# 16-head attention: the row maximum as a repeated column, masked keys overwritten, and a loop over batches written out

### Which function is being tuned?

```python
x = layernorm(features, gm, bm); lat = layernorm(latents, gl, bl)
kv_input = concatenate([x, lat], axis=1)                    # 512 keys a batch
kv_mask = concatenate([masks, ones((b, q_len), bool)], axis=1)[:, None, None, :]
q = heads(lat @ Wq) * SCALE; k = heads(kv_input @ Wk); v = heads(kv_input @ Wv)
sim = einsum('bhqd,bhfd->bhqf', q, k)
sim = sim - stop_gradient(max(sim, axis=-1, keepdims=True))
sim = where(kv_mask, sim, -inf)
out = einsum('bhqf,bhfd->bhqd', softmax(sim, axis=-1), v)
return heads_joined(out) @ Wo
```

### What was edited?

- `nmax`, the negated row maximum, is stored in bfloat16, and `spread_max`, the diagonal and the ones are gone. The products that subtract the maximum take the column of `nmax`, repeated 128 times, as the stationary operand and the identity as the moving one: four products of 256 columns a half step in place of two of 512.
- The mask row is gone from the row scores. VectorE overwrites, once a batch, the masked context rows of the key and value input (both halves) with a latent's row; the projections of keys and context values wait for that. The bias of masked keys in the exponential stays.
- The three turns of the loop are written out as straight code on the four engines.
- Before the steps, the value projection of the first latent tile moves up to second place.

```diff
-        m.diag = sb("diag", [P, 2, 512], BF16)
-        m.nmax = sb("nmax", [P, 2, I, 2])
+        m.nmax = sb("nmax", [P, 2, I, 2], BF16)
...
-        BEFORE = [("q", 0, 0), ("k", 0, 0), ("k", 0, 1)] + [("v", 0, a, 0) for a in range(KT - 1)]
+        BEFORE = [("q", 0, 0), ("v", 0, I, 0), ("k", 0, 0), ("k", 0, 1)] + [("v", 0, a, 0) for a in range(I)]
...
                 elif kind == "k":
+                    pe.wait_ge(s.keys_ready, it + (b + 1))
...
-                    pe.matmul(bank_rm[h][:, :], m.q2h[r, p % 4, i * P:(i + 1) * P], m.k2h[r, p % 2, :], start=True, stop=False)
-                for h in range(2):
-                    r = slice(DH2 * h, DH2 * h + DH2)
-                    ins = pe.matmul(bank_rm[h][:, 0:S], m.first_row[r, :], m.maskrow[r, :], start=False, stop=True)
+                    ins = pe.matmul(bank_rm[h][:, :], m.q2h[r, p % 4, i * P:(i + 1) * P], m.k2h[r, p % 2, :], start=True, stop=True)
...
                 if half == 0:
-                    pe.wait_ge(s.c_D_ready, it * PAIRS + (2 * p + 2))
+                    pe.wait_ge(s.c_max_done, it * PAIRS + (2 * p + 2))
                 for h in range(2):
-                    less = m.diag[:, p % 2, h * S:(h + 1) * S].unsqueeze(1).to_broadcast([P, 2, S])
-                    ins = pe.matmul(pair[h][:, :].rearrange("p (k c) -> p k c", k=2), m.onesb[:, :], less, start=False, stop=True)
+                    o = pair[h][:, :].rearrange("p (k i c) -> p k i c", k=2, i=I)
+                    for i in range(I):
+                        less = m.nmax[:, p % 2, i, h:h + 1].to_broadcast([P, P])
+                        ins = pe.matmul(o[:, :, i, :], less, m.identb[:, :].unsqueeze(1).to_broadcast([P, 2, P]), start=False, stop=(i == I - 1))
...
-            with pe.Fori(0, B - 1) as it:
+            for it in range(B - 1):
...
-            def spread_max(it, p, i):
-
-                dve.wait_ge(s.c_max_done, it * PAIRS + (2 * p + i + 1))
-                dst = m.diag[:, p % 2, :].rearrange("p (h i c) -> p h i c", h=2, i=I)[:, :, i, :]
-                dve.tensor_tensor(dst, m.identb[:, :].unsqueeze(1).to_broadcast([P, 2, P]), wide(m.nmax[:, p % 2, i, :], P), ALU.mult)\
-                    .then_inc(s.c_D_ready, 1)
...
+            def valid_keys(b):
+
+                dve.wait_ge(s.lat_lo, b + 1)
+                for kv in (m.kvTh, m.kvTl):
+                    ins = dve.copy_predicated(kv[:, b, 0:S], m.masked[:, b, :], kv[:, b, S:S + 1].to_broadcast([P, S]))
+                ins.then_inc(s.keys_ready, 1)
```

More of the change, by code:

```diff
@@ L145, in build @@
         m.causal = sb("causal", [P, W0], BF16)
-        m.onesb = sb("onesb", [P, P], BF16)
-        m.first_row = sb("first_row", [P, P], BF16)
         m.zero16 = sb("zero16", [M_ROWS, S])
@@ L164, in build @@
         m.mask_col8 = sb("mask_col8", [P, B, I], U8)
-        m.maskb = sb("maskb", [P, B, S], BF16)
-        m.maskrow = sb("maskrow", [P, S], BF16)
+        m.masked = sb("masked", [P, B, S], U8)
         m.maskcol = sb("maskcol", [P, B, I])
@@ L321, in build @@
         s.maskb_ready = sem("maskb_ready")
-        s.maskrow_ready = sem("maskrow_ready")
+        s.keys_ready = sem("keys_ready")
         s.x1_var = sem("x1_var")
@@ L373, in build @@
         s.c_max_done = sem("c_max_done")
-        s.c_D_ready = sem("c_D_ready")
         s.c_P_lo = sem("c_P_lo")
@@ L974, in job @@
                     _, b, a, half = j
+                    if a < I:
+                        pe.wait_ge(s.keys_ready, it + (b + 1))
                     r, w = slice(a * P, (a + 1) * P), slice(half * 512, (half + 1) * 512)
@@ L1012, in row_max @@
                     pe.wait_ge(s.c_pj_free, it * PJ + (k_no[p] + 1))
-                    pe.wait_ge(s.maskrow_ready, it + (p // HP2 + 1))
                     if p >= 3:
@@ L1093, in pe_c @@
                 job(0, (-1, p), j)
-                if p == 1:
+                if p == 2:
                     row_max(0, 0, 0)
-                if p == 2:
+                if p == 3:
                     row_max(0, 0, 1)
@@ L1189, in act_c @@
                 step(0, t)
-            with act.Fori(0, B - 1) as it:
+            for it in range(B - 1):
                 for t in range(SPLIT_AT, SPLIT_AT + HP2):
@@ L1254, in take_max @@
                 dve.tensor_reduce(m.nmax[:, p % 2, i, :], banks[:, 6:8, :], AX.X, ALU.max, negate=True).then_inc(s.c_max_done, 1)
-            def spread_max(it, p, i):
-                dve.wait_ge(s.c_max_done, it * PAIRS + (2 * p + i + 1))
-                dst = m.diag[:, p % 2, :].rearrange("p (h i c) -> p h i c", h=2, i=I)[:, :, i, :]
-                dve.tensor_tensor(dst, m.identb[:, :].unsqueeze(1).to_broadcast([P, 2, P]), wide(m.nmax[:, p % 2, i, :], P), ALU.mult)\
-                    .then_inc(s.c_D_ready, 1)
-            def take_mask(b):
-                dve.tensor_copy(m.maskrow[:, :], m.maskb[:, b, :]).then_inc(s.maskrow_ready, 1)
+            def valid_keys(b):
[3 more added lines that the diff above has]
+                ins.then_inc(s.keys_ready, 1)
             def add_x3(it, b, i, bank):
@@ L1284, in step @@
                     take_max(it, t + 1, 0)
-                    spread_max(it, t + 1, 0)
                 if "c" in jobs:
@@ L1289, in step @@
                     take_max(it, t + 1, 1)
[L1290 to L1293, removed]
                 if "f" in jobs:
@@ L1302, in step @@
                     low(it, (t, "h"), jobs["h"])
+            valid_keys(0)
             for p, j in enumerate(BEFORE):
                 low(0, (-1, p), j)
-                if p == 0:
-                    take_mask(0)
-                if p == 1:
+                if p == 2:
                     take_max(0, 0, 0)
-                    spread_max(0, 0, 0)
-                if p == 2:
+                if p == 3:
                     take_max(0, 0, 1)
-                    spread_max(0, 0, 1)
             for t in range(SPLIT_AT):
@@ L1320, in dve_c @@
                         latent_stats(dve, stats, [B - 1], 2 + t)
-            with dve.Fori(0, B - 1) as it:
-                ch.loop(it, HP2)
+                        valid_keys(1 + t)
+                if t == 3:
+                    valid_keys(B - 1)
+            for it in range(B - 1):
                 for t in range(SPLIT_AT, SPLIT_AT + HP2):
                     step(it, t)
-            ch.end_loop(B - 1)
             for t in range(STEPS_C - HP2 + SPLIT_AT, STEPS_C):
@@ L1380, in pool_c @@
                     latent_rstd(2 + t)
-            with pool.Fori(0, B - 1) as it:
+            for it in range(B - 1):
                 for t in range(SPLIT_AT, SPLIT_AT + HP2):
@@ L1707, in _ @@
                     split(3 + b)
[L1708 to L1711, removed]
             pool.wait_ge(s.small2_in, 16 * N_SMALL2)
-            pool.tensor_scalar(m.maskb[:, :, :], m.mask_u8[:, :, :], BIG, -BIG, ALU.mult, ALU.add)
+            pool.tensor_scalar(m.masked[:, :, :], m.mask_u8[:, :, :], -1.0, 1.0, ALU.mult, ALU.add)
             pool.tensor_scalar(m.maskcol[:, :, :], m.mask_col8[:, :, :], BIG, -BIG, ALU.mult, ALU.add).then_inc(s.maskb_ready, 1)
```

### What did one profiled run look like?

The page is one execution under the profiler, slowest core; times in us unless marked ns, Lnnn a source line. Parts: engine busy times, 40 slices in busy tenths (PEclk is TensorE's granted clock), DMA queues, the critical chain, the costliest instruction groups (busy, mean ns, idle before and its releaser), DMA issues.

```text
span 793.1 us, 16175 instructions
## 1 busy us (share of the span) xinstructions
PE 620.9 (78%) x5721; PEld 378.5 (48%) x5721; DVE 624.5 (79%) x1103; ACT 326.3 (41%) x565; POOL 417.8 (53%) x353
## 2 busy tenths in 40 slices
PE   5499757797388388473288999899989997879997
PEld 5276512443254254252134545455555555656776
DVE  4747899679969969959769898779869886478885
ACT  1432200421231131131146776567657665355561
POOL 5423355146527627695736656456446555236661
PEclk9999968689589689666579999999999998899998
DMA  7211000000000000023100000000000000000001
GB/s 195 73 33 54 27 1 0 1 1 1 0 1 0 0 0 0 0 79 106 27 0 2 2 2 2 2 2 2 2 3 2 2 2 3 1 1 0 0 0 28
DMA packets 14168, 13.04 MB, mean 16 GB/s; under 512 B 3120, under 2 KB 11936, under 8 KB 14112
## 3 DMA queue, kind: packets, MB, share of 16 engines
q1 hardware_dynamic: 14112, 12.25, 5.3%
HBM read 11.72 MB, written 0.52 MB: 15 GB/s over the span
## 4 chain that ended last, share of the span: by engine, by line
PE 46%; DVE 36%; issue 11%; ACT 3%; POOL 1%; DVEq 1%; DMA 1%; ACTq 0%; SPq 0%; POOLq 0%; PEld 0%
DVE nmax L1254 5%; DVE work L722 5%; DVE work L780 5%; PE banks L1730 4%; PE banks L1040 3%; PE banks L470 2%; PE banks L1045 2%; PE banks L1071 2%; PE banks L1436 2%; PE banks L1437 2%; PE banks L1022 2%; PE banks L1438 2%; PE banks L472 2%; PE banks L471 2%; PE banks L955 2%
## 5 line engine op out<-in xcount | busy, mean ns | idle before, releaser
L1375 POOL TENSOR_TENSOR attn<-work,attn 128x512 f16<-128x512 f32 (+1 forms) x96 | 145.0, 1513 | 119.5 <-ACT attn L1164 119.5
L1254 DVE TENSOR_REDUCE nmax<-banks 128x2 f32<-128x1024 f32 x64 | 78.0, 1218 | 17.9 <-PE banks L1025 16.9
L722 DVE TENSOR_TENSOR work<-banks,gatev 128x512 f32<-128x512 f32 x120 | 79.0, 682 | 14.2 <-PE banks L472 13.8
L1163 ACT ACTIVATE work<-banks,maskbias 128x512 f32<-128x512 f32 x64 | 43.9, 686 | 79.2 <-PE banks L1045 79.2
L1483 POOL TENSOR_SCALAR work<-work 128x512 f16<-128x512 f32 x64 | 53.1, 854 | 37.2 <-ACT work L1415 34.6
L470 PE MATMUL banks<-weights,xbTh 128*128 128x512 f16 x120 | 49.6, 414 | 28.0 <-DVE work L722 26.1
L1421 DVE TENSOR_TENSOR work<-work 128x512 f16<-128x512 f32 x64 | 56.7, 942 | 13.4 <-POOL work L1483 13.4
L1260 DVE TENSOR_TENSOR diag<-identb,nmax 128x256 bf16<-128x256 bf16 x64 | 64.0, 999 | 2.1
L850 POOL TENSOR_TENSOR work<-work 128x512 f32<-128x512 f32 x24 | 30.4, 1266 | 62.0 <-DVE work L722 59.7
L1730 PE MATMUL banks<-ident,work 128*128 128x128 f32 x276 | 54.4, 337 | 8.5 <-DVE work L1930 3.0
L1063 PE MATMUL banks<-work,attn 128*128 128x65 f16 x512 | 51.8, 196 | 9.5 <-DVE nmax L1254 6.0
(11 more groups left out here) (280 smaller groups left out, 1943.4 us busy)
## 6 DMA issues: line engine op xcount, KB each, us to landing
stage<-in_L_ffn_w SPq DMA_DIRECT2D x8, 512.0 KB, 3.9
stage<-in_L_ffn_Wkv SPq DMA_DIRECT2D x4, 640.0 KB, 3.9
stage<-in_L_ffn_Wq SPq DMA_DIRECT2D x2, 640.0 KB, 4.9
xt<-in_x SPq DMA_DIRECT2D x1, 512.0 KB, 4.2
ct<-in_ctx SPq DMA_DIRECT2D x1, 512.0 KB, 5.8
wo<-in_L_xattn_Wo SPq DMA_DIRECT2D x1, 512.0 KB
stage<-in_L_xattn_Wv SPq DMA_DIRECT2D x1, 512.0 KB, 3.5
stage<-in_L_xattn_Wq SPq DMA_DIRECT2D x1, 512.0 KB, 3.3
```

Of the source, the lines that this page charges most:

```text
L722: dve.tensor_tensor(heads8(m.prod[:, k, e, :]), heads8(bank_pj[c % 2][:, :]), wide(g, DH1), ALU.mult).then_inc(s.prod_ready, 1)
L1254: dve.tensor_reduce(m.nmax[:, p % 2, i, :], banks[:, 6:8, :], AX.X, ALU.max, negate=True).then_inc(s.c_max_done, 1)
L1375: pool.tensor_tensor(m.Pl[:, p % 2, kts, :], m.Pf[:, kts, :], m.Ph[:, p % 2, kts, :], ALU.subtract).then_inc(s.c_P_lo, 1)
```

### What were the times without the change?

| What | Before |
|---|---|
| median of 3 runs | 786.33 us |
| profiled execution: its own time, its span | 794.82 us, 793.1 us |
| PE, DVE, ACT, POOL busy in the span | 620.9, 624.5, 326.3, 417.8 us |
| mean granted TensorE clock | 0.881 of full speed |
| row maxima of this attention (L1254) | 64, from 403.8 to 662.3 us |
| PE, DVE busy in 460 to 480 us | 19.16, 18.08 of 20 us |

### What did the forecast say?

The prediction took a cycle through VectorE and TensorE to bound the step, and summed 786 - 21 (diagonal and mask products) - 7 (loop edges) + 1 (overwriting) = 759 us. It predicted 758 us, range 743 to 772 us.

### Faster or slower?

Run time went down by 3.1%.

The median is 763.86 us (759.24 to 764.96 in 4 runs) against 787.39 us before, a ratio of 0.969 with a 95% interval of 0.964 to 0.974: 23.5 us faster. The profiled execution after took 763.59 us, close to its median; that of before took 794.82 us, 7.4 us over its own. The two spans therefore differ by more, 31.2 us, than the medians.

A forecast was written before the change was run, and what follows sets the result against it.

The forecast's parts named there:

- The cycle through VectorE: In the changed stage: row scores, maximum, second scores, second maximum, values and next scores bind the step, with VectorE nearly full.
- TensorE close behind: In the changed stage: TensorE busy 19 of 20 us, so only about 0.65 us a step was expected to come through.
- The diagonal as 0.985 us of VectorE work: Two a step, 64 in all, 63 us busy; on the chain 0.9 us a step, 29 us over 32 steps.
- 0.65 us a step for the diagonal and the mask products together: Gain in the 32 steps from dropping both, limited by TensorE close behind VectorE: 21 us.
- The mask products alone: In the row scores, TensorE loses two mask products a step of about 0.12 us each: 7 us at most.
- The loop's edges at 7 us: Two edges go, each estimated at 3.7 us: 2.43 us of TensorE waiting, then a slower granted clock.
- 1 us for the overwriting of the keys: Eight short VectorE instructions added into time the diagonals leave free: 0 to 3 us, 1 in the sum.
- The loads of a repeated column as the way to a loss: In TensorE's subtraction: 256 unhidden loads at 0.2 us cost 51 us, total about 810 us; chance of slower 0.06.

### Why was the prediction right, and where its sizes were off?

The main cause of the gain is that VectorE no longer makes the diagonal, an instruction with two SBUF operands that was held up by GpSimd's work on SBUF. From the first row maximum to the last, the stage took 258.5 us before and 230.6 us after. A product of the diagonal's form put back alone, its result read by nobody, made it 252.3 us again, and the time 789.4 us where the kernel before ran at 789.8 us on the same chip and the kernel after at 763.9 us on another. Products of the same size with one operand in PSUM, 61 of them, took 0.41 us each and left the stage at 231.9 us (the kernel at 771.8 us); with both operands in SBUF they took 0.42 to 1.85 us, with a stage of 250.3 us (787.2 us). The Trainium skill ("SBUF — State Buffer", section "Who interferes with whom") says that a VectorE instruction with two SBUF inputs contends with a GpSimd instruction that reads SBUF, and that one with at most one SBUF input, outside the two-port modes, does not. By that, the traces agree: 0.42 to 2.22 us for the first kind and 0.408 to 0.413 us for the second.

- The direction and the total: 758 us was forecast and 763.9 us measured, inside 743 to 772 us; the forecast gain was 28 us and the measured one 23.5 us. That the total came so close is in part luck: in the two profiled executions the stage gave back 27.9 us, the start lost 6.0 us of which the sum had 1, and the last stretch, in no term of the sum, was 9.3 us shorter.
- The cycle through VectorE as what bound the steps, and TensorE close behind: right. Before, ordinary steps alternated between about 7.2 and 8.1 us; after, they take 6.84 and 7.05 us, and the chain there is TensorE piece by piece.
- The diagonal as 0.985 us of VectorE work, 63 us in all: the number is right and its reading is not. About 0.42 us of it is the instruction's own time, and the rest is waiting for GpSimd. VectorE was called nearly full with 18 of 20 us busy, but it had room for 25 us of further work, as the products with a PSUM operand showed. What it had no room for were the held-up ones: with the product that nobody reads, every other step had one of 1.19 us between its two maxima, which cost 0.76 us, and one of 2.19 us behind the second, which cost 0.55 us; the other steps hardly changed.
- 0.65 us a step for the diagonal and the mask products together, 21 us: close. Of the stage's 27.9 us, 22.6 us are left when the 5.3 us of the loop's edges are taken off. With the diagonal put back the stage grew by 21.5 us, with the mask row put back by 4.6 us; together with the edges that is 31.4 us, so the parts overlap by 3.5 us. The mask products alone were put at 7 us at most: each of the two pairs a step costs 0.11 us where TensorE binds, and the 4.6 us are net of the stage's first five steps, which were 1.7 us shorter together.
- The loop's edges at 7 us: with the loop put back the steps at the two edges took 6.7 us longer, with gaps of 2.30 and 2.36 us again, so the price of an edge was right. But most other steps in the loop were 0.02 to 0.09 us shorter, and the stage was only 5.3 us longer. In the times the loop alone (766.3 us, ratio 0.969 with an interval of 0.960 to 0.979) cannot be told from the kernel after.
- 1 us for the overwriting of the keys: here the sum was short. The first maximum came 6.0 us later. About 2.0 us of that lie between the first query product and the first maximum (5.0 us before, 6.96 us after): the value job moved ahead takes its turn, and the second predicated copy took 2.34 us where the later ones took 0.42 us. With the overwriting left out and the mask row back this stretch was 6.36 us, which points to the order for most of it. The other 4.1 us arise before the changed stage, where the code is the same and the granted clock of TensorE was not: between 280 and 294 us the kernel after went from 0.1 us ahead to 3.4 us behind. From 250 to 300 us the view by stretches has, of before and then of after (busy us by engine, then the clock),

```profile
250.00:300.00 50.00, 31.07 (x224) 18.63 (x223) 41.43 (x59) 12.99 (x30) 24.86 (x17) 0.80 0.00 0
```

```profile
250.00:300.00 50.00, 32.61 (x200) 19.39 (x197) 37.86 (x53) 11.55 (x27) 22.87 (x15) 0.69 0.00 0
```

- The loads of a repeated column as the way to a loss: they did not cost. They take 98 ns, as dense ones, and the four products of a half step take the same 0.54 us as the two did.

One thing stays open. From the last maximum to the end, almost all of it unchanged code, the profiled execution after took 121.5 us and that of before 130.8 us; in the six experiments it took 126.9 to 129.1 us. In the first 20 us of that stretch the granted clock was 1.00 after and 0.68 before, a mixture of the levels of 2.4 and 1.2 GHz; five experiments had 0.83, and the one with 126.9 us had 1.00 as well. So where the clock falls in this stretch differs from kernel to kernel, and why is not shown. Of the 29.6 us between the profiled executions of the kernel after and of the one with the product that nobody reads, 21.7 us lie in the stage and 7.5 us in this last stretch. How much of the 23.5 us is owed to the clock outside the changed stage was not isolated.

### What carries over to other kernels?

A long mean of one VectorE instruction whose shortest instance is half as long can be a wait, not work: look for the engine whose instruction ends when it ends. An SBUF-only operation on VectorE beside a busy GpSimd took up to five times its own time here (2.2 us instead of 0.42), and two of them made a step 1.3 us longer; a form that reads PSUM, or one that TensorE takes over in columns it streams anyway, avoids it. And a profile of the stage is needed beside the time: the straight code and the overwritten keys, with the diagonal kept, made the stage 6.4 us shorter and the first maximum 5.9 us later, and the kernel ran at 790.5 us where the kernel before ran at 789.8 us.

### What did the runs show of the hardware that was not expected?

- A predicated copy of 128x256 float16 in SBUF on VectorE took 0.39 to 0.42 us where no long instruction of GpSimd ran beside it, and 2.34 us at the start of the stage, where it ended 0.28 us behind a GpSimd subtraction of 2.17 us.
- TensorE's load of one bfloat16 column repeated 128 times takes 95 to 101 ns, no longer than a dense 128x128 operand.
- At the inner edges of a hardware loop over 8 steps TensorE stood 2.05 to 2.43 us without work (two edges in the kernel before, two with the loop put back).
